# TensorE multiplies the identity by ones while it waits at the start of three stages; layer 0 copies its rows first and finishes its second 4-bit unit later

## The chip, the cores and the metric

One Trainium2 chip, all 8 NeuronCores. Each core runs the same program on its own inputs: two cores share one of the four batch rows, both compute three layers of it in full, and the last layer for their own half of the 512 positions. No core waits for another. The metric is the device time in microseconds of the slowest core, median of the runs. All times below are microseconds (us).

## The reference

Four layers, each `x = x + attn(xn) * silu(ffn(xn))` with `xn = layernorm(x)`, on `x` of 4 x 512 x 256:

```python
xn = _layernorm(x, axis=-1)
s = _L0_attn_ref(xn, ...)         # selective scan, 16 states, dt = softplus(xn W_x W_dt + b)
g = _silu(_L0_ffn_ref(xn, ...))   # 8 experts, top 2
x = x + s * g
xn = _layernorm(x, axis=-1)
s = _L1_attn_ref(xn, ...)         # gated delta rule, 16 heads, convolution, decays from xn w_alpha
g = _silu(_L1_ffn_ref(xn, ...))   # MLP with 4-bit weights: code & 15, code >> 4, looked up and scaled
x = x + s * g
# layer 2: linear attention and 16 experts; layer 3: latent attention and two experts
```

## The kernel before

The program is written by hand for each engine: every engine has its own list of instructions in a block, and they meet only through semaphores. A layer is one stage with one block; between two blocks stands a barrier of all engines. There is no scheduler: the order on an engine is the order of the code, and an engine that waits holds up everything behind it in its list.

Every stage begins alike. VectorE normalizes the four tiles of 128 rows (`norm_rows`); ScalarE supplies the deviation between its two halves (`norm_deviation`, line 125, which waits for VectorE). TensorE turns each tile with two transpositions of 128x128 through the identity (`turn_rows`, line 134) into banks 0 and 1; ScalarE copies the two banks to `xn_fm`, features on partitions (`keep_turned`, line 143). Everything that multiplies `xn` waits for these copies (semaphore `fm`). At a stage's start TensorE has no work until the first normalized tile.

Stage 0 (`mamba_and_experts`). SP issues the first codes and scales of layer 1's 4-bit weights (`load_codes`), then the small loads (`pairs`, semaphore `load`), then the next codes and the experts' weights. TensorE after the turned rows: `xp` (line 311), the two products for `dt` (315), the router's scores for four tiles (318), then the experts and the rows of the scan. ScalarE: the deviation, `na` (422, 424, which wait for `load`), the copies of `xn_fm` (143), `halve_unit` twice (236, 237), the copy of `xp` (429), a cast (431), then `small(0)` (436, 438) and so on. VectorE: the rows, `take_unit` twice (198, 199: splits the codes of one 4-bit unit), `whole_unit` twice (246 to 249: four operations on 128x512 that need ScalarE's halves), `small(0)` (from 555), `top_logit` (527), `small(1)`, `routing`, `join(0)`, `hidden(0)`, `join(1)`, and then 32 scans (610), one after the other, with the expert work between them. The product of the whole units, the tile `nv_wgt`, is read first in stage 1.

Stage 1 (`delta_rule_and_mlp`). TensorE after the turned rows: the rows of beta and alpha for four tiles (835, 128x32 each, which wait for small loads too), the first four tiles of the projection (854), then the running sums of the decays (842), which need VectorE's chain from line 1485 to 1504. The layer runs in four turns over groups of heads; the codes of later 4-bit weights are loaded in each turn by SP after a semaphore of that turn, and VectorE takes them at line 198.

Stage 2 (`linear_attention_and_experts`). After the turned rows: the queries' projection (1954), the router (1901), keys and values (1960). Stage 3 turns its rows in between other products of TensorE; it calls the same `turn_rows`.

## Time and profile before

| | |
|---|---|
| time of the kernel, median of 3 runs | 901.95 us (900.35 to 987.65) |
| the profiled execution | 900.38 us |
| its span on the slowest core, core 5 | 898.6 us |
| spans of the eight cores | 893.4 to 898.6 us |
| busy on core 5: TensorE, its weight loads, VectorE, ScalarE, GpSimd | 87%, 65%, 71%, 53%, 32% |

The page's second part cuts the span into 40 slices of 22.5 us and gives the busy share in tenths. The clock line, which is the granted clock of TensorE in tenths of full speed, is below 9 in the second and third slice (stage 0), the seventh and eighth (stage 1 begins), the 29th to 31st (stage 2) and the 35th (stage 3):

```profile
PE   4589966588899988999979999899588999899998
DVE  5999986976567967778767688655436666668862
ACT  4666614774467755577655686433333333355552
PEclk9889996699999999999999999999888999799999
```

Busy shares are averages over stages with different limits; what an instruction at a stage's start is worth is read from the rows in order of time.

### The profile page before, as it was taken

Reading aid. Unit: us, or ns where it says so; the run is one execution under the profiler, and the core shown is the slowest. Engines: PE = TensorE matmul, PEld = TensorE weight load, DVE = VectorE, ACT = ScalarE, POOL = GpSimd, SP = SyncE. Lnnn points to the kernel's source line nnn. Section 1 sums busy time; section 2 is a strip of 40 time slices with the busy share of each in tenths; the row PEclk is TensorE's granted clock in tenths of the full one; section 3 lists DMA queues with packets and bytes.
Section 4 is the critical chain, followed back from the end, with each engine's and each line's share of the span. In section 5 each row is a group of like instructions: output and inputs, shape, how many; then the busy total and the mean of one; then the engine's idle time right before and its main releaser. Section 6 shows DMA issues by size and latency. Waiting matters only on the chain. (4 is left out here: it accounts for less than half of the span.)

```text
span 898.6 us, 12443 instructions; the slowest of 8 cores (893.4 to 898.6 us)
## 1 busy us (share of the span) xinstructions
PE 779.5 (87%) x4067; PEld 585.2 (65%) x4067; DVE 635.7 (71%) x1449; ACT 477.3 (53%) x962; POOL 283.2 (32%) x354
## 2 busy tenths in 40 slices
PE   4589966588899988999979999899588999899998
PEld 2244424455896757967669767699465887667777
DVE  5999986976567967778767688655436666668862
ACT  4666614774467755577655686433333333355552
POOL 1165410739366463564536535400110000000000
PEclk9889996699999999999999999999888999799999
DMA  7000004003110003000030040000098400300000
GB/s 199 23 1 0 1 0 124 1 1 89 31 24 24 1 0 120 24 1 24 0 119 24 1 104 1 1 1 1 29 355 265 153 1 1 106 0 1 1 1 12
DMA packets 17439, 41.99 MB, mean 47 GB/s; under 512 B 7392, under 2 KB 8960, under 8 KB 15328
## 3 DMA queue, kind: packets, MB, share of 16 engines
q1 hardware_dynamic: 15712, 30.86, 12.1%
q0 software_dynamic: 1664, 10.34, 3.3%
q8 instruction: 33, 0.54, 0.2%
q14 instruction: 30, 0.25, 0.1%
HBM read 36.67 MB, written 0.26 MB: 41 GB/s over the span
## 5 line engine op out<-in xcount | busy, mean ns | idle before, releaser
L1545 DVE SCALAR_TENSOR_TENSOR dr_qkv<-bank,dr_cw,dr_qkv 128x511 f32<-128x511 f32 (+2 forms) x96 | 71.4, 747 | 7.6 <-ACT dr_qkv L1198 5.0
L1275 ACT ACTIVATE dr_X<-bank 128x256 f32<-128x256 f32 x96 | 36.0, 385 | 68.5 <-PE bank L905 68.4
L919 PEld LDWEIGHTS bank<-dr_W,dr_X 128*128 128x128 f32 x384 | 49.5, 194 | 25.1 <-DVE dr_W L1594 19.2
L854 PE MATMUL bank<-xn_fm,dr_wq 128*128 128x512 f32 x128 | 63.0, 621 | 0.0
L919 PE MATMUL bank<-dr_W,dr_X 128*128 128x128 f32 x384 | 53.0, 282 | 10.3 <-DVE dr_W L1594 10.3
L508 POOL TENSOR_TENSOR ma_dbx<-ma_u,ma_b_row 128x512 f32<-128x512 f32 x32 | 43.1, 1352 | 53.6 <-DVE ma_h L610 34.7
L1445 POOL COPY dr_Lc<-dr_L 128x256 f32<-128x256 f32 x96 | 53.9, 611 | 0.0
L1919 PE MATMUL bank<-e_part,e_w 128*128 128x512 f32 (+1 forms) x200 | 52.8, 407 | 0.6 <-DVE shared L2112 0.6
L610 DVE TENSOR_TENSOR_SCAN ma_h<-ma_da,ma_dbx 128x512 f32<-128x512 f32 x32 | 45.7, 1428 | 1.5 <-POOL ma_dbx L508 0.4
L327 PE MATMUL bank<-ma_hc,ident 128*128 128x512 f32 x64 | 35.5, 640 | 11.7 <-DVE ma_hc L575 11.6
L1919 PEld LDWEIGHTS bank<-e_part,e_w 128*128 128x128 f32 (+1 forms) x200 | 36.9, 193 | 8.9 <-DVE shared L2112 1.2
L1594 DVE TENSOR_TENSOR dr_W<-bank,dr_same 128x256 f32<-128x256 f32 x96 | 37.4, 416 | 6.3 <-PE bank L909 5.6
L2007 ACT ACTIVATE e_hp<-shared 128x512 fp32r<-128x512 f32 (+1 forms) x25 | 15.8, 632 | 47.6 <-DVE shared L2112 47.6
L1607 DVE TENSOR_TENSOR dr_Yb<-dr_Ya,bank 128x256 f32<-128x256 f32 x48 | 20.2, 422 | 29.1 <-PE bank L919 28.6
L865 PE MATMUL bank<-xn_fm,dr_wg 128*128 128x512 f32 x64 | 30.9, 606 | 8.1 <-ACT dr_gt L1233 8.1
L1071 PE MATMUL bank<-dr_wo,dr_o 128*128 128x256 f32 x128 | 31.1, 385 | 7.3 <-DVE s_mix L1706 3.1
L2366 POOL MEMSET mla_wv<- 128x512 f32 x1 | 0.5, 524 | 115.3 <-POOLq L49 115.3
L854 PEld LDWEIGHTS bank<-xn_fm,dr_wq 128*128 128x128 f32 x128 | 23.6, 199 | 20.1 <-issue 19.8
L2109 DVE TENSOR_TENSOR shared<-shared,bank 128x512 f32<-128x512 f32 (+1 forms) x25 | 17.2, 687 | 24.6 <-PE bank L1919 23.4
L1416 POOL TENSOR_SCALAR_AFFINE_SELECT dr_L<-dr_L 128x512 f32<-128x512 f32 x16 | 10.6, 663 | 72.7 <-DVE dr_L L1563 72.7
L1945 PE MATMUL bank<-e_w,e_hp 128*128 128x256 f32 (+1 forms) x200 | 32.2, 306 | 1.0 <-DVE e_hp L2061 1.0
L957 PE MATMUL bank<-xn_fm,nv_wgt 128*128 128x256 f32 x128 | 32.9, 380 | 0.0
(402 smaller groups left out, 2202.6 us busy)
## 6 DMA issues: line engine op xcount, KB each, us to landing
e_w<-in_e_w POOLq DMA_DIRECT2D x4, 1328.0 KB, 20.1
dr_wq<-in_dr_wq SPq DMA_DIRECT2D x4, 1024.0 KB, 6.1
e_w<-in_e_w POOLq DMA_DIRECT2D x1, 2560.0 KB, 28.3
e_w<-in_e_w SPq DMA_DIRECT2D x1, 2048.0 KB, 11.0
dr_wg<-in_dr_wg SPq DMA_DIRECT2D x4, 512.0 KB, 7.8
dr_wo<-in_dr_wo SPq DMA_DIRECT2D x4, 512.0 KB, 3.8
mla_wo<-in_mla_wo SPq DMA_DIRECT2D x1, 2048.0 KB, 12.4
mla_wqn<-in_mla_wqn SPq DMA_DIRECT2D x1, 1536.0 KB, 8.9
```

Of the source, the lines that this page charges most:

```text
L327: pe.matmul(y_ps[k][:], ident[:], hc[:, i % 4, :], start=(n == 0), stop=(n == NS - 1)).then_inc(sig["y_used"], 1)
L508: pool.tensor_tensor(dbx[:, i % 4, :], u[:, k, :], b_row[:, n % 3, :], ALU.mult).then_inc(sig["dbx"], 1)
L610: dve.tensor_tensor_scan(h[:, i % 2, :], da[:, i % DA, :], dbx[:, i % 4, :], 0.0, ALU.mult, ALU.add).then_inc(sig["h"], 1)
L854: last = pe.matmul(ps[TILE[i]][:], wq[:, k, i * P:(i + 1) * P], xn_fm[:, k, :], start=(k == 0), stop=(k == K2 - 1))
L919: last = pe.matmul(ps[WB[j]][:, HW + q * P:HW + (q + 1) * P], X[:, j, q, :], W[:, j, of_pair(q)], start=True, stop=True)
L957: last = pe.matmul(ps[MLP][:, n * HS:(n + 1) * HS], w_[:, gi % 2, k, f * P:(f + 1) * P], xn_fm[:, k, z_ * HS:(z_ + 1) * HS], start=(k == 0 ...
L1275: act.activation(X[:, j].rearrange("p q n -> p (q n)"), ps[XB[j]][:, 0:HW], ACT.Copy).then_inc(sig["xt"], 1)
L1445: pool.tensor_copy(Lc[:, j, s - 1, :].rearrange("p (h n b) -> p h n b", h=HG, n=1 << s), L[:, c].rearrange("p h (b two n) -> p h two n b", ...
L1545: ins = dve.scalar_tensor_tensor(out=qkv[:, i, n:], in0=ps[TILE[i]][:, 0:S - n], scalar=cw[:, i, 3 - n:4 - n], in1=qkv[:, i, n:], op0=ALU. ...
L1594: dve.tensor_tensor(blocks(W[:, j]), blocks(ps[WB[j]][:, 0:HW]), bc(same[s - 1][:], 2, 1 << s), ALU.mult).then_inc(sig["w"], 1)
L1919: last = pe.matmul(ps[2 * (u % 2) + n][0:rows(u), :], l, r, start=(i == 0), stop=(i == len(terms) - 1))
L1945: last = pe.matmul(half_bank(4, t), part_, w2[0:rows(u), u, :], start=(u == 0 and t % 2 == 0 and n == 0), stop=(u == NU - 1 and n == 1), s ...
```

## The change

`stay_busy` multiplies `ones` by the identity into bank 7, which nothing reads, n times; its instructions wait for nothing and signal nothing. `turn_rows` gets a number of them ahead of the first transposition and a number behind the last: 11 and 5 in stage 0, 14 and 5 in stages 1 and 2, none in stage 3. In stage 0 also: the first codes are loaded from ScalarE's queue and no longer from SP's; ScalarE copies the turned rows before it waits for the small loads; the router's scores are taken in two halves; VectorE does the second whole unit after `small(1)` and not before `small(0)`.

```diff
--- before.py
+++ after.py
@@ -125,14 +125,23 @@
     act.activation(n["std"][:], n["mv"][:, :, 1], ACT.Sqrt, bias=g["eps"][:, 0:1]).then_inc(g["ln_sig"]["std"], 1)
 
 
-def turn_rows(pe, g):
+def stay_busy(pe, g, n):
+
+
+    for i in range(n):
+        pe.matmul(g["ps"][7][:, 0:P], g["ones"][:], g["ident"][:], start=True, stop=True)
+
+
+def turn_rows(pe, g, ahead=0, behind=0):
 
     sig = g["ln_sig"]
+    stay_busy(pe, g, ahead)
     for t in range(NT):
         pe.wait_ge(sig["xn"], t + 1)
         for k in range(K2):
             last = pe.transpose(g["ps"][k][:, t * P:(t + 1) * P], g["s"][:, t, k::2], g["ident"][:])
     last.then_inc(sig["turned"], 1)
+    stay_busy(pe, g, behind)
 
 
 def keep_turned(act, g):
@@ -293,7 +302,6 @@
         with nc.Block() as block:
             @block.sync
             def _(sp):
-                load_codes(sp, packed, d, 0)
                 for to, source in pairs:
                     sp.dma_start(to, source).then_inc(sig["load"], 16)
                 load_codes(sp, packed, d, 1)
@@ -304,19 +312,25 @@
 
             @block.tensor
             def _(pe):
-                turn_rows(pe, g)
+                turn_rows(pe, g, 11, 5)
                 pe.wait_ge(sig["load"], 16 * len(pairs))
                 for k in range(K2):
                     pe.wait_ge(ln["fm"], k + 1)
                     last = pe.matmul(ps[GATE][0:MX, :], wx[:, k, :], xn_fm[:, k, :], start=(k == 0), stop=(k == K2 - 1))
                 last.then_inc(sig["xp_ps"], 1)
+                def scores(tiles):
+
+                    for t in tiles:
+                        for k in range(K2):
+                            last = pe.matmul(ps[DOWN][:, t * E:(t + 1) * E], xn_fm[:, k, t * P:(t + 1) * P], router[:, k, :],
+                                             start=(k == 0), stop=(k == K2 - 1))
+                    return last
+
+                scores((0, 1))
                 pe.wait_ge(sig["xp"], 1)
                 for k in range(K2):
                     pe.matmul(y_ps[k][:], wdt[:, k, :], xp[0:R, :], start=True, stop=True).then_inc(sig["dt_ps"], 1)
-                for t in range(CH):
-                    for k in range(K2):
-                        last = pe.matmul(ps[DOWN][:, t * E:(t + 1) * E], xn_fm[:, k, t * P:(t + 1) * P], router[:, k, :], start=(k == 0), stop=(k == K2 - 1))
-                last.then_inc(ex["lg"], 1)
+                scores((2, 3)).then_inc(ex["lg"], 1)
 
                 def reduce(i):
 
@@ -416,13 +430,14 @@
 
             @block.scalar
             def _(act):
+                load_codes(act, packed, d, 0)
                 norm_deviation(act, g, norm)
                 act.preload_act_table_set("natural_log_exp_and_others")
+                keep_turned(act, g)
                 act.wait_ge(sig["load"], 16 * len(pairs))
                 act.activation(na[:], na[:], ACT.Exp).then_inc(sig["na"], 1)
                 act.wait_ge(sig["na"], 1)
                 act.mul(na[:], na[:], -1.0).then_inc(sig["na"], 1)
-                keep_turned(act, g)
                 for unit in range(EARLY_UNITS):
                     halve_unit(act, packed, unit)
                 act.wait_ge(sig["xp_ps"], 1)
@@ -517,8 +532,7 @@
                 norm_rows(dve, g, norm)
                 for unit in range(EARLY_UNITS):
                     take_unit(dve, packed, 0, unit)
-                for unit in range(EARLY_UNITS):
-                    whole_unit(dve, packed, unit, eo)
+                whole_unit(dve, packed, 0, eo)
 
                 def top_logit():
 
@@ -597,6 +611,7 @@
                 small(0)
                 top_logit()
                 small(1)
+                whole_unit(dve, packed, 1, eo)
                 routing()
                 join(0)
                 hidden(0)
@@ -824,7 +839,7 @@
 
             @block.tensor
             def _(pe):
-                turn_rows(pe, g)
+                turn_rows(pe, g, 14, 5)
 
                 def gate_rows():
 
@@ -1946,7 +1961,7 @@
                                              stop=(u == NU - 1 and n == 1), skip_group_check=True)
                     last.then_inc(sig["down"], 1)
 
-                turn_rows(pe, g)
+                turn_rows(pe, g, 14, 5)
                 pe.wait_ge(loaded, 16 * len(pairs))
                 pe.wait_ge(g["ln_sig"]["fm"], K2)
                 for m in range(K2):
```

What stands on TensorE at the start of stage 0, before the change. Each row is a line, an operation, the tile written and those read; `x2` counts instructions, each float32 multiplication as one. Line 134 is the turning, 311 `xp`, 315 `dt`, 318 the router, 353 the first expert:

```order
L134 MATMUL bank<-ident,s_mix 128x128 x8
L311 MATMUL bank<-xn_fm,ma_wx 96x512 x2
L315 MATMUL bank<-ma_xp,ma_wdt 128x512 x2
L318 MATMUL bank<-e_router,xn_fm 128x8 x8
L353 MATMUL bank<-xn_fm,e_w 128x512 x2
```

and with it, where 132 is `stay_busy`, 142 the turning, 319 `xp`, 325 the router and 332 `dt`:

```order
L132 MATMUL bank<-ident,ones 128x128 x11
L142 MATMUL bank<-ident,s_mix 128x128 x8
L132 MATMUL bank<-ident,ones 128x128 x5
L319 MATMUL bank<-xn_fm,ma_wx 96x512 x2
L325 MATMUL bank<-e_router,xn_fm 128x8 x4
L332 MATMUL bank<-ma_xp,ma_wdt 128x512 x2
L325 MATMUL bank<-e_router,xn_fm 128x8 x4
L367 MATMUL bank<-xn_fm,e_w 128x512 x2
```

Sixteen multiplications have come in around the turning, and half of the router has moved ahead of `dt`, which waits for `xp` from ScalarE.

VectorE behind the first whole unit in stage 0, before (246 to 249 are the second whole unit, 555 with 73 and 75 is `small`, 527 and 529 `top_logit`; `routing` follows):

```order
L246 TENSOR_TENSOR shared<-shared 128x512
L247 SCALAR_TENSOR_TENSOR nv_wgt<-shared 128x512
L248 SCALAR_TENSOR_TENSOR nv_wgt<-nv_wgt 128x512
L249 SCALAR_TENSOR_TENSOR nv_wgt<-nv_wgt,shared 128x512
L555 TENSOR_SCALAR ma_wz<-ma_az 128x512
L73 TENSOR_SCALAR ma_dt<-ma_az 128x512
L75 SCALAR_TENSOR_TENSOR ma_dt<-ma_dt,ma_az 128x512 x3
L527 MAX e_m<-bank 128x8 x4
L529 TENSOR_SCALAR e_nm<-e_m 128x4
L555 TENSOR_SCALAR ma_wz<-ma_az 128x512
L73 TENSOR_SCALAR ma_dt<-ma_az 128x512
L75 SCALAR_TENSOR_TENSOR ma_dt<-ma_dt,ma_az 128x512 x3
```

and at the same place with the change (569 with 73 and 75 is `small`, 541 and 543 `top_logit`, 255 to 258 the second whole unit; `routing` follows):

```order
L569 TENSOR_SCALAR ma_wz<-ma_az 128x512
L73 TENSOR_SCALAR ma_dt<-ma_az 128x512
L75 SCALAR_TENSOR_TENSOR ma_dt<-ma_dt,ma_az 128x512 x3
L541 MAX e_m<-bank 128x8 x4
L543 TENSOR_SCALAR e_nm<-e_m 128x4
L569 TENSOR_SCALAR ma_wz<-ma_az 128x512
L73 TENSOR_SCALAR ma_dt<-ma_az 128x512
L75 SCALAR_TENSOR_TENSOR ma_dt<-ma_dt,ma_az 128x512 x3
L255 TENSOR_TENSOR shared<-shared 128x512
L256 SCALAR_TENSOR_TENSOR nv_wgt<-shared 128x512
L257 SCALAR_TENSOR_TENSOR nv_wgt<-nv_wgt 128x512
L258 SCALAR_TENSOR_TENSOR nv_wgt<-nv_wgt,shared 128x512
```

The four operations of the second unit have moved from ahead of the first `small` to behind the second. On ScalarE, from the block's start, before:

```order
L125 ACT_TABLE_LOAD
L125 ACTIVATE ln_std<-ln_mv,eps 128x4
L420 ACT_TABLE_LOAD
L422 ACTIVATE ma_na<-ma_na 128x32
L424 ACTIVATE ma_na<-ma_na 128x32
L143 ACTIVATE xn_fm<-bank 128x512 x2
```

and with the change (196 and 197 are the codes' two loads, 152 the copy of the turned rows, 438 and 440 `na`):

```order
L196 DMA nv_code<-in_nv_gate_w 128x512
L197 DMA shared<-in_nv_gate_s 128x512
L125 ACT_TABLE_LOAD
L125 ACTIVATE ln_std<-ln_mv,eps 128x4
L435 ACT_TABLE_LOAD
L152 ACTIVATE xn_fm<-bank 128x512 x2
L438 ACTIVATE ma_na<-ma_na 128x32
L440 ACTIVATE ma_na<-ma_na 128x32
```

The two loads stand ahead of the table load, and the copies of the turned rows ahead of `na`.

## Rows read from the trace of the kernel before

**Rows 1.** Timeline, core 5, stage 0: start, us, engine, line, operation, [idle before <- releaser]

```profile
5.99 1.28 ACT L125 ACT_TABLE_LOAD   x1 [5.99 <-PEq L49]
...
9.76 1.98 PE L134 MATMUL bank<-ident,s_mix 128*128 128x128 f32 x8 [9.76 <-DVE s_mix L119]
...
12.59 0.23 ACT L422 ACTIVATE ma_na<-ma_na 128x32 f32<-128x32 f32 x1 [3.04 <-DMA ma_dp<-in_ma_d]
...
12.98 1.06 ACT L143 ACTIVATE xn_fm<-bank 128x512 f32<-128x512 f32 x2
...
13.71 3.64 PE L311 MATMUL bank<-xn_fm,ma_wx 128*96 128x512 f32 x4 [1.97 <-ACT xn_fm L143]
...
15.12 0.69 DVE L246 TENSOR_TENSOR shared<-shared 128x512 f32<-128x512 f32 x1 [3.11 <-ACT shared L237]
...
15.49 0.62 ACT L237 ACTIVATE shared<-nv_sg 128x512 f32<-128x512 int32 x1
...
17.39 0.59 ACT L429 ACTIVATE ma_xp<-bank 96x512 f32<-96x512 f32 x1 [1.27 <-PE bank L311]
...
18.03 1.98 PE L315 MATMUL bank<-ma_xp,ma_wdt 64*128 64x512 f32 x4 [0.68 <-ACT ma_xp L429]
...
19.91 0.63 ACT L438 ACTIVATE ma_az<-ma_az 128x512 f32<-128x512 f32 x1
...
21.26 0.42 DVE L555 TENSOR_SCALAR ma_wz<-ma_az 128x512 f32<-128x512 f32 x1
...
42.66 1.22 DVE L610 TENSOR_TENSOR_SCAN ma_h<-ma_da,ma_dbx 128x512 f32<-128x512 f32 x1
```

**Rows 2.** Timeline, core 6, stage 0, ScalarE and VectorE

```profile
14.38 0.23 ACT L422 ACTIVATE ma_na<-ma_na 128x32 f32<-128x32 f32 x1 [4.29 <-DMA ma_dp<-in_ma_d]
...
44.75 1.22 DVE L610 TENSOR_TENSOR_SCAN ma_h<-ma_da,ma_dbx 128x512 f32<-128x512 f32 x1
```

**Rows 3.** Timeline, core 5, stage 1

```profile
134.66 1.28 ACT L125 ACT_TABLE_LOAD   x1 [7.70 <-PEq L49]
...
138.29 1.98 PE L134 MATMUL bank<-ident,s_mix 128*128 128x128 f32 x8 [6.54 <-DVE s_mix L119]
...
141.54 3.60 PE L835 MATMUL bank<-nv_acc,xn_fm 128*128 128x32 f32 x16 [1.27 <-ACT xn_fm L143]
...
149.58 0.43 DVE L1504 TENSOR_TENSOR nv_acc<-nv_acc,dr_na 128x16 f32<-128x16 f32 x4
...
150.68 0.19 PEld L854 LDWEIGHTS bank<-xn_fm,dr_wq 128*128 128x128 f32 x1 [0.24 <-issue]
151.11 0.19 PEld L854 LDWEIGHTS bank<-xn_fm,dr_wq 128*128 128x128 f32 x1 [0.24 <-issue]
...
154.54 0.33 PE L842 MATMUL bank<-nv_acc 128*128 128x64 f32 x2
```

**Rows 4.** By stretch, core 5: length, busy (instructions) per engine, PEclk (granted clock), DMA, GB/s

```profile
144.90:150.30 5.40, 5.40 (x9) 2.30 (x9) 4.12 (x23) 3.34 (x8) 0.00 (x0) 0.50 0.56 182
150.30:154.60 4.30, 4.30 (x13) 1.91 (x11) 0.03 (x1) 0.69 (x1) 0.00 (x0) 1.00 0.00 0
...
654.90:658.90 4.00, 4.00 (x5) 1.81 (x6) 1.80 (x2) 0.15 (x1) 0.00 (x0) 0.50 1.25 314
...
774.90:778.30 3.40, 3.40 (x21) 3.40 (x21) 0.31 (x1) 1.68 (x3) 0.00 (x0) 0.50 0.92 301
778.30:781.70 3.40, 3.40 (x14) 1.85 (x14) 2.66 (x7) 1.18 (x2) 0.00 (x0) 0.99 0.53 204
```

**Rows 5.** Timeline, core 5, stage 2

```profile
647.40 1.28 ACT L125 ACT_TABLE_LOAD   x1 [5.66 <-PEq L49]
...
654.89 5.64 PE L1954 MATMUL bank<-xn_fm,shared 128*128 128x512 f32 x8 [1.27 <-ACT xn_fm L143]
...
660.37 1.85 PE L1901 MATMUL bank<-e_router,xn_fm 128*128 128x16 f32 x16
```

**Rows 6.** Line 134, core 5: duration ns min/median/max, first and last start

```profile
L134 PE MATMUL bank<-ident,s_mix x32: 417/421/489, 9.8 to 776.4; 128*128 128x128 f32 x32
```

**Rows 7.** Waits, core 5, 165 to 640: us in total, times, longest us

```profile
DVE nv_m L198 <- DMA shared<-in_nv_gate_s: 6.5, 3, 3.1
```

## The prediction

> **What bounds the kernel now.** I read the start of each stage in the order of time on core 5, the core of the profile, then the clock in the table by stage. Four stages follow each other, a barrier between them, and no core waits for another, so the slowest core's span is the time: 898.6 us of span in an execution of 900.38.
>
> Stage 0 (layer 0). All engines leave the barrier at 5.99 [rows 1]. TensorE has nothing to do until the first normalized rows at 9.76, and its eight transpositions end at 11.74. ScalarE then should copy them out, but stands before `na`, which waits for the small loads: at 12.59 the idle time is put down to a DMA, and the copy starts at 12.98. From there ScalarE works for 3.13 to the end of the second half unit (15.49 + 0.62 = 16.11) and would take `xp`, but the four L311 records need 3.64, so `xp` is copied at 17.39. VectorE is busy almost without a gap from 15.12 to the first scan at 42.66. So scan 0 comes 29.7 after the copy. Core 6, whose loads land later, shows the same: ScalarE starts `na` at 14.38, copies 0.40 later, and scans at 44.75, 29.97 after [rows 2]. Stage 0 begins as VectorE's own queue, started by ScalarE's copy, not by TensorE.
>
> Stage 1 (layer 1). Barrier left at 134.66, transpositions at 138.29, L835 at 141.54 [rows 3]. TensorE then has 16 records of L835 and 16 of L854 before L842, the sums of the decays, at 154.54, while their input is ready on VectorE at 149.58 + 0.43 = 150.0. TensorE is 4.5 late, and everything of the layer comes behind L842. Why: the granted clock is 0.50 from 144.90 to 150.30, and 1.00 after [rows 4], the levels of 1.2 and 2.4 GHz. Stage 2 has the same form: barrier left at 647.40, L1954 (8 records, the queries' projection) at 654.89, and the router's 16 records of L1901 from 660.37 [rows 5]; the clock is 0.50 from 654.90 to 658.90 [rows 4] and up behind it, as L1901's records show.
>
> **What a record costs.** A float32 multiplication is one row in the order and two records in the trace. 512 columns: L311 4 records in 3.64, about 0.85 each and a tail, at 1.2 GHz; L854 0.43 apart (150.68, 151.11) at 2.4 GHz [rows 1, 3]. 128 columns: the transpositions 8 in 1.98, 0.21 each and a tail, L835 16 in 3.60, 0.21 each; the 16 of L1901 in 1.85, 0.11 each. So one dummy (two records of 128 columns) is 0.43 or 0.21: 11 of them 4.7 or 2.4, 14 of them 6.0 or 3.0, and the five behind 2.1 or 1.1.
>
> **When the clock opens.** From the start of uninterrupted full-sized work to the rise: L311 from 13.71, and L315 at 18.03 already runs 4 records in 1.98, so 3.6 to 4.3; L1954 from 654.89 to 658.90, 4.0; L854 from 144.95 to 150.30, 5.4 [rows 1, 3, 4, 5]. I take 3.5 to 5.4 after the first dummy.
>
> **Stage 1, minus 4.0.** Dummies from 134.66; open at 138.2 to 140.1. By then 8 to 12 of the 14 are done, the rest take 0.21 each: the queue is free at 139.4 to 140.4, where the rows are all there at about 139.2. The transpositions follow at 0.11 each and end at 140.4 to 141.3, against 140.27: plus 0.1 to 1.0, I take 0.4. The five behind need 1.1, inside the 1.27 that TensorE waits for ScalarE's copies anyway (140.27 to 141.54); cold they would need 2.1 and cost 0.9. Then L835 16 x 0.11 = 1.8 instead of 3.4, and L854 16 x 0.43 = 6.9 instead of 9.6: 8.6 in place of the 13.0 from 141.54 to 154.54. L842 goes to 141.54 + 0.4 + 8.6 = 150.5, minus 4.0. VectorE's input follows L835, so it is there at 150.0 - 1.6 + 0.4 = 148.8 and not late. That is what would be late next, 1.7 behind. A gain needs L835 to start on time: where the small loads come up to 1.4 later it starts later, before and after alike.
>
> **Stage 2, minus 2.0.** Open at 650.9 to 652.8; the same working puts the end of the transpositions within 0.6 of where it is, so no shift. L1954 is 8 x 0.43 = 3.4, L1901 16 x 0.11 = 1.8: 5.2 instead of the 7.2 from 654.89 to 662.1 (L1901's last record starts before 660.37 + 1.85). What follows is TensorE's queue at 2.4 GHz already.
>
> **Stage 0, minus 0.6.** Moving `load_codes` to ScalarE puts two issues of 0.4 ahead of its table load: 5.99 + 0.8 + 1.28 = 8.1 against the 7.95 at which the deviation ran (ScalarE waits there for VectorE), plus 0.15, and takes 0.85 off SP's queue, so the small loads are there at 11.7 instead of 12.55. Eleven dummies end at 10.1 to 10.7, the transpositions at 11.1 to 12.0; copy at 11.6 instead of 12.98. ScalarE then does copies, `na` (0.39) and halves: 3.13 + 0.39 = 3.5, `xp` at 15.2. L311 at 2.4 GHz (start 12.5, 1.7 long) is inside that; at 1.2 GHz it would end at 17.3 and nothing would be won. From `xp` to the end of `Exp` it is 20.54 - 17.39 = 3.15 [rows 1]: VectorE can begin `small(0)` at 18.4 instead of 21.26, 2.9 earlier. But of the two whole units, (21.26 - 15.12) / 2 = 3.1 each with GpSimd's disturbance and 2.7 without, the second now stands behind: 2.7 of the 2.9 go back. Core 5 gains 0.2, core 6, which waited 1.8 longer for its loads, 1.4. I take 0.6. The router's scores in two halves lie in TensorE's wait for `xp` and cost nothing; without that cover, 0.9. The unit moved is needed first in stage 1.
>
> Sum: 4.0 + 2.0 + 0.6 = 6.6; 900.38 - 6.6 = 893.8. The median of the runs shown, 901.95, is 1.6 above the profiled execution, the lowest is 900.35; against the median the forecast is minus 0.9%.
>
> **A rule that speaks against it.** Each stage puts eight transpositions between the dummies and the real work, and all 32 of L134 have a record of 0.42, the slow level [rows 6]. In stage 3 the clock is 0.50 from 774.90 to 778.30, a stretch that holds the eight transpositions of that stage (the last starts at 776.4), and 0.99 from 778.30 on [rows 4, 6]. So the row has a rise right behind them. The Trainium skill (TensorE: Matmul & The Clock Gate, Part 4: PE-mode transpose) says that transpositions do not count as busy for the gate and the full clock does not engage for them. By that rule, the trace does not agree where it can be read.
>
> **The rivals.**
> *The clock falls back over the transpositions.* The dummies open it, and L835, L854, L1954 run slow as before. Then stages 1 and 2 give nothing and keep the late transpositions, plus 0.4, stage 0 gives 0 (`xp` at 17.3): 900.8. For it: nothing in 0.9 us of transpositions feeds a clock that is sensitive to idleness; against it the rise at 778.30. Chance 0.06.
> *The dummies are late and never pay.* If the clock stays at 1.2 GHz through them, they are an obstacle: stage 1: 134.66 + 6.0 = 140.7, transpositions to 142.6 instead of 140.27, five behind 2.1 against 1.24: plus 3.2. Stage 2: 647.40 + 6.0 = 653.4, plus 2.6. Stage 0: 10.7, transpositions to 12.6, L311 until 18.4, `Exp` at 21.5 and a unit of 2.7 behind it: plus 2.9. Sum plus 8.7: 909.1. It decides from an opening later than 6.0 behind the barrier; the longest of the three rows is 5.4. Chance 0.07.
> *The head start is given back in stage 1.* VectorE waits three times, up to 3.1 us, for the codes of the next weights [rows 7]. If those landings came at fixed times, 4.0 + 0.6 would be waited away: 900.38 - 2.0 = 898.4. For it: 6.5 us of waits, and memory is shared by the cores. Against it: SP issues these loads behind a semaphore of the layer's own work, so they move with it. Chance 0.17.
> *More than forecast.* The clock is open before the first row and the waits of rows 7 fall well: stage 1 minus 5, stage 2 minus 3, stage 0 minus 1.4: 891.0 and below. Chance 0.12.
>
> **How the numbers follow.** The forecast has 0.58, with 891 to 896.5 as its own range: minus 3.5 and minus 1.4 where the clock opens late in one stage, and some 1 to 2 us by which the waits of rows 7 vary. For 8 in 10 I take 890 to 899: it holds the forecast, the third and most of the fourth case, and leaves out most of the first two. All cases lie within 2% (883.9 to 920.0 around 901.95; a difference below that this kernel's measurement can hardly tell): same 0.95, faster 0.03 for a shift through stage 1 that I have not seen, slower 0.02.
>
> **What would show it.** In the changed kernel: L835 and L854 0.11 and 0.43 apart from their first record; L842 some 16 behind the barrier instead of 19.9, by 15.8 right; L1954 to the last of L1901 5.2; clock 1.00 before the copies in stages 1 and 2. Stage 0: the copy right behind the transpositions, `xp` 3.5 later, and a gap of 1 to 2 us on VectorE between the first whole unit and `small(0)`. Wrong if transpositions start over 1.5 later than before behind the barrier, if L835 still takes 3.4, or if the span between L842 and the end of stage 1 grows by what L842 gained.

## The result and the profile after

| | before | after |
|---|---|---|
| time, median of 5 runs each | 901.78 us | 896.27 us |
| the profiled execution | 900.38 us | 893.95 us |
| its span on the slowest core | 898.6 us (core 5) | 892.2 us (core 0) |
| spans of the eight cores | 893.4 to 898.6 | 888.9 to 892.2 us |

The ratio is 0.9938, 95% interval 0.992 to 0.9956: 0.6% faster, within the 2% called the same. The profiled executions differ by 6.4 us, the forecast was 6.6. In some executions of any kernel one or more pairs of cores show a lower granted clock (about 0.93, in a few 0.8) and take 20 us or more longer; the ratios compare executions without most of that, and the runs below that have no ratio, and double_ahead, whose ratio is unclear for this reason, are read by the steps of their traces.

The page's second part after the change, to be laid beside the one of before: in the clock line the seventh slice (stage 1's begin) rose from 6 to 9 and the 30th (stage 2's) from 8 to 9, while the third, in layer 0, went from 8 to 7 (the page of before is of core 5, this one of core 0). The eighth stays at 6: in core 0 the clock is 0.50 from 157.2 to 170.9, behind the running sums of stage 1, where the multiplications at the stage's start do not reach; of the 30 us behind the running sums it is low for 16.0 in the mean of the cores, before and after alike.

```profile
PE   5589977588999988999989999899798999899998
DVE  4999997977677966778766688655436666568862
ACT  4666624774567654577555676433333333345552
PEclk9879999699999999999999999999898999799999
```

**Stage 1.** TensorE in core 4, in time (start, us, engine, line, operation; L132 are the multiplications of the identity, L142 the transpositions, L850 the small rows (L835 before), L869 the projections (L854), L857 the running sums (L842)); the answer to [rows 3]:

```profile
135.97 4.84 PE L132 MATMUL bank<-ident,ones 128*128 128x128 f32 x28 [2.94 <-PEq L49]
140.65 1.11 PE L142 MATMUL bank<-ident,s_mix 128*128 128x128 f32 x8
141.60 1.28 PE L132 MATMUL bank<-ident,ones 128*128 128x128 f32 x10
143.03 1.94 PE L850 MATMUL bank<-nv_acc,xn_fm 128*128 128x32 f32 x16
146.34 8.59 PE L869 MATMUL bank<-xn_fm,dr_wq 128*128 128x512 f32 x16 [1.37 <-DMA dr_wq<-in_dr_wq]
154.77 0.33 PE L857 MATMUL bank<-nv_acc 128*128 128x64 f32 x2
```

The clock of the same core by stretch (columns as in [rows 4]):

```profile
138.00:139.10 1.10, 1.10 (x8) 1.10 (x7) 0.84 (x6) 1.08 (x2) 0.00 (x0) 0.51 0.20 38
139.10:142.00 2.90, 2.90 (x27) 2.90 (x27) 2.90 (x12) 0.89 (x4) 0.00 (x0) 1.00 0.88 180
145.90:149.30 3.40, 2.96 (x4) 1.41 (x5) 2.73 (x12) 2.26 (x6) 0.00 (x0) 0.50 0.83 198
149.30:152.00 2.70, 2.70 (x7) 1.23 (x7) 0.87 (x9) 1.15 (x2) 0.00 (x0) 1.00 0.53 205
```

The clock rises at 139.1, the transpositions take 1.11 instead of 1.98 and the small rows 1.94 instead of 3.60. Then there is something that the kernel before didn't have: the projections wait 1.37 for the load of `dr_wq`, and the clock is at 0.50 again from 145.9 to 149.3, under the first of the projections. The sixteen take 8.59 here and 7.1 in a core in which it stays up.

**Stage 2**, core 0, answer to [rows 5]: L1969 and L1916 are the queries' projection and the router's scores (L1954, L1901), and L1975 the next.

```profile
643.14 6.03 PE L132 MATMUL bank<-ident,ones 128*128 128x128 f32 x28 [4.77 <-PEq L49]
649.01 1.12 PE L142 MATMUL bank<-ident,s_mix 128*128 128x128 f32 x8
...
651.39 3.67 PE L1969 MATMUL bank<-xn_fm,shared 128*128 128x512 f32 x8
654.90 1.85 PE L1916 MATMUL bank<-e_router,xn_fm 128*128 128x16 f32 x16
656.61 5.64 PE L1975 MATMUL bank<-shared,xn_fm 128*128 128x256 f32 x25
```

From 651.39 to 656.61 are 5.2 us, in this core and in all eight, where it was 7.2 in core 5 and 7.4 in the mean of the cores.

**Stage 0**, core 0, answer to [rows 1]:

```profile
6.94 4.37 PE L132 MATMUL bank<-ident,ones 128*128 128x128 f32 x22 [6.94 <-PEq L49]
...
12.40 1.09 ACT L152 ACTIVATE xn_fm<-bank 128x512 f32<-128x512 f32 x2 [1.72 <-PE bank L142]
12.80 0.43 DVE L207 TENSOR_SCALAR nv_m<-nv_code 128x512 int32<-128x512 int32 x1 [1.00 <-DMA shared<-in_nv_gate_s]
...
14.12 1.96 PE L319 MATMUL bank<-xn_fm,ma_wx 128*96 128x512 f32 x4 [0.64 <-DMA ma_dp<-in_ma_d]
...
16.58 0.57 ACT L444 ACTIVATE ma_xp<-bank 96x512 f32<-96x512 f32 x1
...
19.75 0.43 DVE L569 TENSOR_SCALAR ma_wz<-ma_az 128x512 f32<-128x512 f32 x1 [1.34 <-ACT ma_az L453]
...
43.78 1.22 DVE L625 TENSOR_TENSOR_SCAN ma_h<-ma_da,ma_dbx 128x512 f32<-128x512 f32 x1
```

The copy stands right behind the transpositions, but the projection L319 and `na` wait for the last small load, `ma_dp`. That is so in cores 0, 1 and 2, by 0.6 to 0.9 us. In the other five `ma_dp` has landed by then, and `na` follows the copy without a wait, as in core 5:

```profile
12.59 1.08 ACT L152 ACTIVATE xn_fm<-bank 128x512 f32<-128x512 f32 x2 [2.34 <-PE bank L142]
13.56 0.23 ACT L438 ACTIVATE ma_na<-ma_na 128x32 f32<-128x32 f32 x1
```

Every core has its own starts, so I read the steps as means over the eight cores of a profiled execution, each worked out from the same rows: "first scan" from the trace's start; "to x" from the end of the last scan of layer 0 to the first transposition of stage 1; "turning" the transpositions; "to rows" from their end to the small rows; "rows to sums" from the small rows to the running sums; "stage 1" the sum of the four; "stage 2" from the end of stage 1's last projection to the k projection (L1975); "end" the mean of the spans (left out for three runs whose spans hold such longer cores).

| kernel | first scan | to x | turning | to rows | rows to sums | stage 1 | stage 2 | end |
|---|---|---|---|---|---|---|---|---|
| before | 43.38 | 10.65 | 1.98 | 1.66 | 12.60 | 26.89 | 19.64 | 896.5 |
| after | 43.39 | 12.10 | 1.12 | 1.38 | 9.79 | 24.38 | 17.81 | 890.8 |
| order_only | 45.55 | 10.65 | 1.98 | 1.87 | 12.38 | 26.88 | 19.65 | 896.9 |
| busy_only | 42.83 | 12.39 | 1.23 | 1.39 | 10.20 | 25.22 | 17.51 | – |
| busy_again | 43.01 | 11.83 | 1.21 | 1.67 | 9.52 | 24.23 | 17.72 | 890.2 |
| busy_s1 | 43.48 | 11.81 | 1.16 | 1.27 | 9.86 | 24.09 | 19.51 | 894.5 |
| busy_s2 | 43.44 | 10.65 | 1.98 | 1.71 | 12.63 | 26.97 | 17.58 | 895.8 |
| by_transposes | 43.66 | 10.84 | 1.43 | 2.07 | 10.36 | 24.70 | 17.01 | 891.5 |
| double_ahead | 45.47 | 14.95 | 1.12 | 1.45 | 8.94 | 26.45 | 20.87 | – |
| wq_early | 42.90 | 12.26 | 1.16 | 1.42 | 8.94 | 23.78 | 17.69 | 890.2 |
| best10 | 43.93 | 10.83 | 1.32 | 3.78 | 11.40 | 27.33 | 17.01 | 893.2 |
| no_behind | 43.14 | 11.83 | 1.16 | 1.56 | 10.62 | 25.17 | 17.59 | 891.6 |
| together | 42.88 | 11.16 | 1.44 | 1.27 | 9.24 | 23.11 | 17.05 | 888.9 |
| one_queue | 46.33 | 11.08 | 1.42 | 1.27 | 9.70 | 23.47 | 17.12 | – |

Of the 5.65 us (896.47 to 890.82) stage 1 has 2.51, stage 2 1.83, stage 0 nothing. The other 1.3 lie in the long middles (0.4 in layer 0's scans, 0.3 in stage 1, 0.6 in stages 2 and 3), which vary as much between kernels that are equal there (from the first to the last scan 83.8 to 85.0).

### The profile page after: what moved, and what is told of

Read it like the earlier page. It is cut to its first block and busy times, and to the rows that moved or that the text cites. A ratio compares the mean times of both kernels' runs of the same rounds, so it can differ in the third digit from the quotient of the medians.

```text
span 892.2 us, 12659 instructions; the slowest of 8 cores (888.9 to 892.2 us)
## 1 busy us (share of the span) xinstructions
PE 784.5 (88%) x4175; PEld 596.1 (67%) x4175; DVE 633.2 (71%) x1449; ACT 476.9 (53%) x962; POOL 283.7 (32%) x354
## 5 line engine op out<-in xcount | busy, mean ns | idle before, releaser
L869 PE MATMUL bank<-xn_fm,dr_wq 128*128 128x512 f32 x128 | 60.3, 597 | 0.2 <-DMA dr_wq<-in_dr_wq 0.2
L2022 ACT ACTIVATE e_hp<-shared 128x512 fp32r<-128x512 f32 (+1 forms) x25 | 15.8, 633 | 47.6 <-DVE shared L2127 47.6
L869 PEld LDWEIGHTS bank<-xn_fm,dr_wq 128*128 128x128 f32 x128 | 22.5, 190 | 18.8 <-issue 18.2
L1086 PEld LDWEIGHTS bank<-dr_wo,dr_o 128*128 128x128 f32 x128 | 23.4, 190 | 14.6 <-issue 6.5
```

Source lines behind the costliest of these rows:

```text
L869: last = pe.matmul(ps[TILE[i]][:], wq[:, k, i * P:(i + 1) * P], xn_fm[:, k, :], start=(k == 0), stop=(k == K2 - 1))
L1086: last = pe.matmul(out_cols, o[:, c % 2, h, :], wo[:, h, :], start=(h == 0), stop=(h == HG - 1))
```

## The experiments

**One part alone.** order_only leaves out all multiplications of the identity:

```diff
-                turn_rows(pe, g, 11, 5)
+                turn_rows(pe, g)
```

and the same twice with 14, 5. busy_s1 and busy_s2 are the kernel before with `turn_rows(pe, g, 14, 5)` in stage 1 or in stage 2 alone. A fourth has the multiplications of all three stages in the kernel before; it ran twice, as busy_only, which has no ratio, and as busy_again, which has one. The expectation for order_only has the small loads issued by ScalarE too; in the kernel that ran, as in the changed one, they stay with SyncE.

> The changed kernel without any multiplication of the identity: only what the change does to the order of the start (codes and small loads issued by ScalarE, the second whole unit later). The traces of before and of the changed kernel agree at the first scan to 0.01 us (mean of the cores), and 5.65 us were won in all, about 2.5 of it in stage 1 and 1.8 in stage 2. Theory A, by milestones: the order is worth nothing alone, and what the multiplications win in stage 0 is used up before the scan: ratio to before 0.999 to 1.002 (900.9 to 903.5). Rival B, of the prediction's stage 0: the two parts of it pay only together, and the order alone costs time since the layer's rows then run at half clock beside a later second unit: 902.5 to 904, ratio 1.001 to 1.002. Rival C: the order carries part of the gain: ratio under 0.998.

> The kernel before with the multiplications in stage 1 alone. The two traces give 2.5 us from the last scan to the running sums of stage 1 (26.88 to 24.38, mean of the cores), where the prediction had 4.0. Theory A: the gain is what the milestones say and the rest is held back by the load of dr_wq, for which the projections of stage 1 now wait (0.3 to 1.5 us): 2.2 to 3.0 us, ratio 0.9967 to 0.9976. Rival B, the prediction's sum: 4.0 us, ratio 0.9956. Rival C, the head start is given back later in stage 1: under 1 us, ratio over 0.999. In the trace of this run the first projection's row should again end its wait with dr_wq.

> The kernel before with the multiplications in stage 2 alone. Theory A, as the traces (19.64 to 17.81 us from the end of stage 1 to the end of the k projection) and as the prediction: 1.8 to 2.0 us, ratio 0.9977 to 0.9982; eight q and sixteen k and v multiplications take 5.2 us in place of 7.4. Rival: the later stages give it back, ratio over 0.9995.

> The same kernel as busy_only (the multiplications alone, with the kernel before's order at the start), beside other kernels on an undisturbed chip. From the traces so far the reordered start saves 0.66 us from the moment that ScalarE has dr's small loads of layer 0 (ma_na) to the first scan (30.34 to 29.68; 30.18 here), but that moment came 0.67 us later in the changed kernel and 0.39 sooner in busy_only. Theory A: the reorder is worth nothing over the multiplications, ratio 0.992 to 0.9955 as for the changed kernel. Rival B, the reorder is what makes the multiplications of stage 0 pay: ratio 0.9955 to 0.998, first scan at 43.4 or later.

Measured: order_only has its first scan 2.17 later than before (rival B, and more than it said): `small(0)` starts 0.39 sooner, and the second whole unit behind it costs 2.57. In stages 1 and 2 it is before's kernel, and its cores end only 0.4 later in the mean. busy_s1 has 2.8 us less in stage 1, busy_s2 2.1 less in stage 2, and neither touches the start of the other's stage: as steps the two gains are independent. In the mean end of the cores busy_s1 is 2.0 lower and busy_s2 only 0.6, as its stage 1 behind the running sums, where its program is before's, took 1.9 longer; neither run has a ratio, so that each gain by itself is shown in its step and not in the kernel's time. busy_again has a ratio of 0.9947 (0.9912 to 0.9983), with the first scan at 43.01. So the multiplications alone give the changed kernel's gain, as far as the two intervals can tell, and the new order at the start costs 2.2 us at the first scan without them, and about nothing with them (43.39, 42.90 and 42.88 in three traces with the order, 43.01 and 42.83 without).

**Do transpositions open the clock?** `stay_busy` issues transposes:

```diff
-    for i in range(n):
-        pe.matmul(g["ps"][7][:, 0:P], g["ones"][:], g["ident"][:], start=True, stop=True)
+    for i in range(10 * n // 7):
+        pe.transpose(g["ps"][7][:, 0:P], g["ones"][:], g["ident"][:])
```

> The changed kernel with transposes in place of the multiplications of the identity: 15 ahead in stage 0 and 20 in stages 1 and 2, 7 behind, into the same bank. At half clock eight of them take 1.98 us in the kernel before, so 20 fill the 4.8 us that the multiplications fill. The Trainium skill (TensorE: Matmul & The Clock Gate, Part 4) has it that transposes do not open the clock. By that rule the clock stays at 1.2 GHz until the small rows or the projections, as before: q and k together take 7.2 to 7.4 us in stage 2 in place of 5.2, and the transposes ahead only cost, since they end 5 us after their start where the rows are ready after 3.6: ratio to before 1.000 to 1.005. Rival, that any busy TensorE opens it: the granted clock rises before the rows' own transpositions, as in the changed kernel, ratio 0.992 to 0.996.

Ratio 0.9928 (0.9893 to 0.9963). TensorE and the clock in core 1, stage 1:

```profile
135.74 4.04 PE L132 MATMUL bank<-ident,ones 128*128 128x128 f32 x20 [2.95 <-PEq L49]
139.62 1.19 PE L142 MATMUL bank<-ident,s_mix 128*128 128x128 f32 x8
```

```profile
135.90:139.30 3.40, 3.40 (x18) 3.40 (x18) 2.86 (x15) 2.67 (x3) 0.00 (x0) 0.50 0.44 75
139.30:142.00 2.70, 2.27 (x19) 2.03 (x17) 2.70 (x11) 1.51 (x4) 0.00 (x0) 1.00 0.91 348
```

Since the barrier TensorE has done nothing but transposes, and the clock goes from 0.50 to 1.00 at 139.3, before the rows' own. Over the sixteen begins of stages 1 and 2 it rises 2.8 to 5.9 us after the first transpose, ahead of any other work, in all but one, where it had not fallen. The rival holds. The Trainium skill (TensorE: Matmul & The Clock Gate, Part 4: PE-mode transpose) has it that the full clock does not engage for transposes of this mode; in this trace it does. The prediction had read this from a rise behind stage 3's transpositions, where other work ran too; here it is shown. Twenty transposes are also shorter than 28 records: stage 2 has 17.01, 0.8 less than the changed kernel.

**What late ones cost, and what those behind bring.** double_ahead has `turn_rows` with 22, 28, 28 ahead, no_behind has 11, 0 and 14, 0.

> The changed kernel with 22, 28 and 28 multiplications ahead in place of 11, 14 and 14: the price of multiplications that run on when the rows are ready. Fourteen more at full clock, two records of 0.115 us each, are 3.2 us in stages 1 and 2 and 2.5 in stage 0. Theory A, TensorE sets the end of each begin and all of it is on the path: later than the changed kernel by 3.2 + 3.2 us and up to 2.5 in stage 0, in all 6.4 to 8.9 us, ratio to before 1.001 to 1.004. Rival B, in stage 1 the wait for dr_wq hides part of it (the projections wait 0.3 to 1.5 us there): 4.5 to 6.4 us, ratio 0.999 to 1.001.

> The changed kernel without the five multiplications behind the transpositions. They fill 1.28 us, in which TensorE waits for ScalarE's copy (the small rows follow the transpositions by 1.27 with them and without them). Theory A, they change nothing: the clock has risen ahead of the transpositions and stays there over 1.3 us of waiting; running sums 24.4 us after the last scan and q to k 5.2 us, as in the changed kernel, ratio 0.992 to 0.9955. Rival B, they hold the clock: without them it falls in stage 1 or 2 in some cores, the small rows take 2.9 to 3.4 us there in place of 1.94 or q and k 7.2 in place of 5.2, ratio 0.9955 to 0.998.

double_ahead has 1.0237 (1.013 to 1.0344), from which its price can't be read. Its trace gives the price in each stage against the changed kernel: first scan +2.08 (45.47), stage 1 +2.07 (26.45), stage 2 +3.06 (20.87), 7.2 in all: theory A, with rival B's deduction in stage 1. Its cores 2 to 5 end at 899.2 to 901.4, later than any of before's (893.4 to 898.6). no_behind is 0.9949 (0.9921 to 0.9977); the clock stays up through stage 2, but in stage 1 it falls in six of eight cores (three in the changed kernel), and "rows to sums" is 10.62 against 9.79: rival B, in stage 1 alone, some 0.8 us in one trace of each; by their times the two kernels can't be told apart. Core 4 of no_behind:

```profile
141.59 1.12 PE L142 MATMUL bank<-ident,s_mix 128*128 128x128 f32 x8
143.97 1.94 PE L850 MATMUL bank<-nv_acc,xn_fm 128*128 128x32 f32 x16 [1.27 <-ACT xn_fm L152]
147.07 8.83 PE L869 MATMUL bank<-xn_fm,dr_wq 128*128 128x512 f32 x16 [1.16 <-DMA dr_wq<-in_dr_wq]
```

```profile
148.00:151.40 3.40, 3.40 (x5) 1.35 (x4) 2.77 (x17) 2.07 (x4) 0.00 (x0) 0.50 0.83 214
```

Here TensorE waits twice, and 0.9 us after the second wait the clock is down. One wait is enough in cores 2, 6 and 7: they have the 1.27 alone, and the clock falls 0.9 to 2.1 us behind it; in cores 1 and 5 the same wait brings no fall. In the changed kernel, where the five fill it, no core falls without a further wait.

**The wait for dr_wq.** The kernel of wq_early that ran keeps the load on SyncE: only `tri` goes behind it, so that `dr_wq` is the fourth issue (1.3 us after the barrier), not the fifth; the expectation names ScalarE, which is not what was done in it. best10 issues it from ScalarE, first of all, has 8, 10 and 10 ahead, `tri` behind as well, and before's order in stage 0. The lines below are wq_early's.

```diff
-        pairs = [(wba, d["dr_wba"]), (dtb[:], d["dr_dtb"].partition_broadcast(P)), (na[:], d["dr_loga"].partition_broadcast(P)), (tri, d["c_tri"])]
-        steady = [(lmask[:], d["c_lmask"][:, 0, :]), (rw[:], d["dr_rms"])]
+        pairs = [(wba, d["dr_wba"]), (dtb[:], d["dr_dtb"].partition_broadcast(P)), (na[:], d["dr_loga"].partition_broadcast(P))]
+        steady = [(tri, d["c_tri"]), (lmask[:], d["c_lmask"][:, 0, :]), (rw[:], d["dr_rms"])]
...
                     pe.wait_ge(pre["la"], NG)
+                    pe.wait_ge(pre["part"], 16 * len(steady))
```

> The changed kernel with the load of dr_wq issued by ScalarE as the first thing of stage 1, some 1.8 us sooner than SyncE issues it as its fifth, and with the table of the running sums (tri, 64 KB) behind it. Theory A, the projections of stage 1 wait for dr_wq and the clock falls again in three cores while they do: the wait is gone, the running sums follow the small rows by 8.7 us in every core (8.7 to 11.7 now), 1.0 us less in the mean and up to 3 us in a core, ratio to before 0.990 to 0.994 against 0.9938 of the changed kernel. Rival B, the transfers are slower side by side and the small rows (their 32 KB) come later instead: the running sums where they were, 153.0. Rival C, the clock falls again there for another reason than the wait: a drop after 145 us in two or three cores though L869 waits for nothing.

> The multiplications in the order of the kernel before (no part of stage 0 moved), 8 ahead in stage 0 and 10 in stages 1 and 2, 5 behind, and dr_wq loaded early as in wq_early. In the changed kernel the multiplications ahead end 1.2 us after the first rows are ready in stages 1 and 2 (139.7 against 138.5 in core 3). Theory A: ten end there, the clock is open by then in most cores (3.1 us after the first in core 3), and the transpositions start 0.9 us sooner: stage 1 and stage 2 each 0.5 to 0.9 us better, with the load another 1.0, and the scan at 42.8 as in busy_only; 889 to 892.5 us where cores are undisturbed, ratio 0.986 to 0.990. Rival B: in cores where the clock opens 4 us after the first or later, it is still half open at the transpositions, and what is won at the start is lost in them: stages 1 and 2 as with 14, ratio 0.991 to 0.993.

wq_early: 0.9928 (0.9892 to 0.9964). In no core do the projections wait for `dr_wq`, and in seven of eight the sums follow the small rows by 8.73:

```profile
143.01 1.94 PE L850 MATMUL bank<-nv_acc,xn_fm 128*128 128x32 f32 x16
144.79 7.11 PE L870 MATMUL bank<-xn_fm,dr_wq 128*128 128x512 f32 x16
```

In the eighth, core 1, the small rows wait 1.19 for ScalarE's copy, which stands behind the small loads, and the clock falls again (10.43): rival C, in one core. Stage 1 has 0.6 less than the changed kernel, in a trace; in the time it can't be told from it. Theory A for the rest. best10: 0.9964 (0.9938 to 0.9991), a higher ratio than the changed kernel's with overlapping intervals; in its trace stage 1 is 2.95 longer, though stage 2 is 0.8 better (17.01, theory A for ten ahead). ScalarE in core 4, stage 1:

```profile
135.49 0.37 ACTq L1178 DMA_DIRECT2D dr_wq<-in_dr_wq  x1
...
143.32 0.21 ACT L1182 ACTIVATE dr_na<-dr_na 128x16 f32<-128x16 f32 x1 [4.42 <-DMA dr_na<-in_dr_loga]
143.57 0.21 ACT L1184 ACTIVATE dr_na<-dr_na 128x16 f32<-128x16 f32 x1
143.69 1.07 ACT L152 ACTIVATE xn_fm<-bank 128x512 f32<-128x512 f32 x2
```

The 1 MB issued first on ScalarE's queue holds up the 8 KB loads on SyncE's: `dr_dtb` and `dr_na` land 7.1 and 7.0 us after their issue (4.2 and 5.2 in wq_early's core 4), ScalarE waits for `dr_na` with the copy queued behind, TensorE gets its rows 2.5 to 5.1 us after the transpositions, and the clock falls again in all eight cores. Neither theory had this. best10 changes the queue of `dr_wq` and the time of its issue together, and which of the two delays the small loads is not shown: wq_early, which moves it one place forward on the same queue, already has `dr_na` landing 4.1 after its issue in the mean of the cores where the changed kernel has 3.0 (best10 6.5).

**All of it.** together: 8, 10 and 10 ahead, `tri` behind `dr_wq`, a semaphore of its own for `dr_wba`, and the copy first in ScalarE's order:

```diff
+                keep_turned(act, g)
                 act.wait_ge(pre["load"], 16 * len(pairs))
...
-                keep_turned(act, g)
```

> The changed kernel with 8 multiplications ahead in stage 0 and 10 in stages 1 and 2, and in stage 1: tri behind dr_wq (as in wq_early), the small rows of TensorE wait for their own weights (dr_wba) alone instead of for all small loads, and ScalarE copies the turned rows before it waits for dr_loga. In best10 the copy stood behind that wait and the small rows started 2.5 to 5.1 us after the transpositions (1.27 without a wait). Theory A: the three waits are gone, the small rows follow the transpositions by 1.3 us in every core, the running sums the small rows by 8.7, and ten multiplications end with the rows ready: running sums 22.7 to 23.3 us after the last scan (24.4 in the changed kernel, 23.8 in wq_early), end of stage 1 to k 17.0 (17.8): 888 to 890 by the mean end of the cores (890.8), 892 to 894 us, ratio to before 0.990 to 0.9925. Rival B: with an earlier stage 1 the next small load (dr_loga, dr_dtb) ends VectorE's chain to the running sums: 24 us or more, ratio 0.992 to 0.996. Rival C: with ten the clock is still at 1.2 GHz at the transpositions in half the cores: they take 1.5 to 2.0 us and the gain is halved.

Ratio 0.9903 (0.9864 to 0.9941), four of the six runs at 891.75 to 895.02, with a median of 892.5. "To rows" is 1.27 in all cores, stage 1 23.11, stage 2 17.05: theory A in these numbers, with rival C's slower transpositions (1.44) as the smaller part. One of the three waits is not gone: the small rows come sooner, and in four cores the projections wait for `dr_wq` again, by 0.1 to 1.1. In one of them, core 1, the clock falls and the sums follow the small rows by 11.55:

```profile
144.21 8.83 PE L871 MATMUL bank<-xn_fm,dr_wq 128*128 128x512 f32 x16 [0.94 <-DMA dr_wq<-in_dr_wq]
```

together has the lowest ratio here; beside it busy_again has a median of 895.3 of the same chip. Against the changed kernel's own ratio the intervals overlap.

**Stage 0's loads.** one_queue is together with the codes of layer 0 issued by SyncE behind the six small loads:

```diff
-                load_codes(act, packed, d, 0)
...
+                load_codes(sp, packed, d, 0)
                 load_codes(sp, packed, d, 1)
```

> The kernel of together with the codes of layer 0's first load issued by SyncE behind the six small loads instead of by ScalarE beside them. In the changed kernel ma_dp lands 4.1 to 4.6 us after its issue where the kernel before has 2.8 to 3.4, and ScalarE and TensorE's first projection wait for it (scan 29.68 after ma_na in every core). Theory A, the slow landing is the second queue's traffic beside it: ma_dp lands 2.8 to 3.4 after its issue again, ma_na starts 0.7 to 1.0 us sooner after SyncE's first issue (5.9 to 6.0 in place of 6.9 to 7.4, the codes permitting), the first scan 0.3 to 1.0 us sooner; if the codes, now some 1.9 us later, don't hold VectorE and ScalarE up: ratio 0.988 to 0.992. Rival B: the codes come too late, take_unit and halve_unit wait and ScalarE's copy of the projection stands behind halve_unit: the first scan 0 to 1.5 us later, 29.68 becomes more than 30.0, ratio 0.990 to 0.993. Rival C, the landing is slow for another reason (the load of x of the block ahead): ma_dp lands 4 us after its issue and nothing moves but the codes.

Loads in stage 0, issue to landing (last column), first of the changed kernel in core 0, then of one_queue in core 2:

```profile
ma_dp<-in_ma_d SPq DMA_DIRECT2D x1, 1.0 KB, 4.6
```

```profile
ma_dp<-in_ma_d SPq DMA_DIRECT2D x1, 1.0 KB, 2.4
```

Over the cores it is 3.5 to 4.9 (mean 4.1) in the changed kernel, 2.3 to 4.3 (3.2) before, and 1.9 to 3.3 (2.2) in one_queue. Theory A for the landing, rival B for the time, and more than it said: the small loads come faster, but the codes too late. VectorE waits 5.61 us for them in core 5, and the first scan is 3.5 us later than in together (46.33). The expectation has ScalarE and the first projection waiting for `ma_dp` in the changed kernel; that is so in three cores of eight.

```profile
16.78 0.43 DVE L207 TENSOR_SCALAR nv_m<-nv_code 128x512 int32<-128x512 int32 x1 [5.61 <-DMA shared<-in_nv_gate_s]
```

## Why the prediction was right, and where it was not

The sum was 6.6, and 6.4 (profiled) or 5.5 (medians) came. It is nearer than its terms deserve, and that is luck: one term was right and two were too big, and together they gave 4.3 of the 6.6 by the table. Some 1.3 us more lie in the long middles, which the change does not touch, and 0.8 is the step from the mean of the cores to the slowest one.

- **When the clock opens**: 3.5 to 5.4 us after the first were forecast; over the 24 begins of the changed kernel's eight cores it is 2.9 to 6.1 (3.1 in core 4's stage 1 above, 139.1 - 135.97), and 12 of the 24 lie outside what was forecast, on either side. Right in kind, too narrow.
- **Stage 2, minus 2.0**: 1.83 by the table, 2.1 in busy_s2; 5.2 instead of 7.2 in core 5 and 7.4 in the mean. "No shift" of the transpositions was right to 0.4: they start 1.2 later and take 0.9 less.
- **Stage 1, minus 4.0**: 2.5. The mechanism was right and the term mis-sized at the step "L835 + L854 in 8.6 instead of 13.0". In the three cores where nothing else happened it is 8.73; the mean is 9.79, and core 5's 13.0 was itself 0.4 above the mean of before. The prediction named VectorE's input as what would be late next, with 1.7 to spare. Late next was the load of `dr_wq`, which nobody waited for while TensorE was slow. In two cores the wait alone makes it 9.2 and 9.3, and in three the clock falls again about it: 10.8, 11.1 and 11.7 (the first of these also waits 0.89 before the small rows, behind a small load). wq_early takes the wait for `dr_wq` away, and seven cores have 8.73. From the first multiplication to L842 it is 17.3 in the mean, 15.8 only in one core.
- **The multiplications' length**: "the queue is free at 139.4 to 140.4" with rows there at 139.2 was right in kind, and was counted as plus 0.4 for the end of the transpositions; 0.6 came. In cores 5 and 7 the clock opened 6.0 and 5.8 after the first, so that nearly all fourteen ran at 1.2 GHz, and the transpositions started 2.4 later than before, over the 1.5 that the prediction had named as a sign of being wrong; in stage 2 two cores are 1.65 later. Even there the rows behind ran at 2.4 GHz (8.73), so late multiplications did not mean that nothing was won, as the rival on them had it. Ten instead of fourteen bring the end of the transpositions 0.8 sooner in stage 1 (12.26 + 1.16 in wq_early, 11.16 + 1.44 in together) and in stage 2 (17.81 to 17.05). Choosing fewer was not considered.
- **The five behind, hidden in 1.27**: right that they cost nothing; that they are worth 0.8 us in stage 1 was not seen.
- **Stage 0, minus 0.6**: nothing. That 2.7 of 2.9 would go back for the second whole unit was right: `small(0)` starts 2.56 sooner in the mean (21.91 to 19.35), and from there the scan takes 2.57 longer. Of the 0.6, the 0.2 of core 5 became 0.6 later, and the 1.4 of core 6 was 1.2. The step that was mis-sized is "copy at 11.6 instead of 12.98": by the means the copy starts at 12.43 instead of 13.43, as the transpositions end 0.4 later than before and not sooner. "Small loads there at 11.7 instead of 12.55" failed too: they are issued 0.8 sooner and `ma_dp` lands at 13.1 as before (4.1 after its issue instead of 3.2), while the codes move beside it on ScalarE's queue. This holds up `na` and the projection in cores 0, 1 and 2 alone, 0.3 in the mean; in the other five `na` stands behind the copy.
- **Rivals**: that the clock falls back over the transpositions is excluded by L850 at 1.94 (3.60 before) and by by_transposes. Late multiplications cost what the rival feared only at twice the number, 7.2 us against the changed kernel. That the head start is given back in stage 1 is excluded: from the running sums to the end of stage 1 it is 484.8 against 485.1.

## What to carry to other kernels

When work is made faster at a stage's start, list every load that the faster engine reaches and compare its landing, not only the next compute chain: here, in three cores of eight, the projections came 0.5 to 1.5 us late and the clock fell again beside it, which cost another 1.5 to 1.7. Warm TensorE only until the first rows are ready (fourteen were four too many), and fill the short wait behind as well. A load that matters can be brought forward by its place within one queue, at a price for the small loads ahead of it (3.0 to 4.1 us for `dr_na`); a large one issued first on a second queue cost them far more (6.5).

## What the runs showed of the hardware

Transposes alone raise the clock (above). The rise comes 2.9 to 6.1 us after TensorE's first instruction behind a barrier, differing from core to core with the same code. In one core of wq_early and two of busy_again the clock stayed up over stage 1's barrier, and there the ones ahead cost nothing (the transpositions start 3.6 after the first of them). In stage 1 of no_behind a single wait of 1.27 was followed by a fall in cores 2, 6 and 7, and by none in cores 1 and 5. In the changed kernel the clock fell in cores 2, 4 and 6, where the projections came 0.5, 1.5 and 0.7 late, and not in cores 0 and 1, which waited 0.4 and 0.5. It falls at 145.9 in core 4 of the changed kernel, 0.4 before the projections start, and in core 4 of no_behind 0.9 after they start, when TensorE was busy again. The small loads' time to land changes with what moves beside them: for `ma_dp` in stage 0 2.2 us in the mean ahead of the codes (512 KB) on one queue and 4.1 beside them on two, in stage 1 up to 7.8 beside 1 MB issued first. The Trainium skill (DMA: Bandwidth & Descriptors, Issuing engines are not separate DMA queues) has it that the two queues share the same DMA engines; these rows agree.
